# Earlier norms, a key projection in two halves, and output-weight chunks packed by GpSimd in a gated cross-attention block

### What is the reference?

```python
def attention(latents, context):          # per batch: 128 + 128 keys, 16 heads, 4 KV heads, HD = 96
    hidden = concat([context, latents], axis=1)
    q = latents @ Wq.T; k = hidden @ Wk.T; v = hidden @ Wv.T
    attn = softmax(q k^T / sqrt(96)); out = attn v
    return out @ Wo.T                     # Wo is (512, 1536)
x = x + tanh(g_xattn) * attention(layernorm(x), ctx)     # x, ctx: (8, 128, 512) f32
h = layernorm(x)
x = x + tanh(g_ffn) * ((silu(h @ Wg) * (h @ Wu)) @ Wd)    # Wg, Wu (512, 1376), Wd (1376, 512) from 4 bits
```

### Which lines change?

The context is loaded and transposed ahead of x, the first key product is done in two halves (C on the context's tokens, J on x's tokens, N = 256 each, in place of one K with N = 512), and the first norm (l, a) stands between them. The warm-up has 10 transposes in place of 24. Four times three GpSimd copies bring the output weight's head chunks together, so that each of the 12 o jobs is 4 transposes of 128 columns (48 in all, where 80 were); the first score product stands ahead of the o jobs. In the pairs L and A stand inside the value projection; in the last pair N0 and N1 do, and W0 comes earlier. Some feed-forward buffers have other places, and the context's next load is issued one block later than x's.

```diff
 PRO_STEPS = """
-    k0 H0 H1 H2 H3 k1 K0 k2 K1 q0 K2 q1 Q0.0 q2 Q0.1 v0 Q0.2 v1 v2 q3 q4 q5 z Q1.0
-    q6 q7 y Q1.1 Z q8 q9 q10 q11 o6 o7 o8 o9 o10 o11 Q1.2 S8 E8 R8 o0 o1 o2 S9 o3 o4 o5 E9""".split()
+    k0 H2 H3 l k1 C0 a H0 H1 k2 C1 C2 J0 q0 J1 q1 J2 q2 Q0.0 v0 Q0.1 v1 Q0.2 v2 q3 q4 q5 z Q1.0
+    q6 q7 y Q1.1 Z q8 q9 q10 q11 Q1.2 S8 o6 E8 R8 o7 o8 o9 o10 o11 o0 o1 o2 S9 o3 o4 o5 E9""".split()
 PAIR_STEPS = """
-    V0 V1 R1 V2 V3 L
-    P0 Q2.0 S2 D0 O0 A E2 R2 Q2.1
+    V0 V1 R1 L V2 V3 A
+    P0 Q2.0 S2 D0 O0 E2 R2 Q2.1
...
 LAST_STEPS = """
-    V0 V1 R1 V2 V3
-    P0 Q2.0 S2 D0 O0 E2 R2 Q2.1 N0
-    P1 Q2.2 S3 D1 O1 E3 Y0 R3 N1 T0
+    V0 V1 R1 V2 N0 V3 N1
+    P0 Q2.0 S2 D0 O0 E2 R2 Q2.1
+    P1 Q2.2 S3 D1 O1 E3 Y0 R3 W0 T0
     P2 Q3.0 Q3.1 Q3.2 S4 D2 O2 E4 Y1 R4 T1
-    P3 X0 X1 S5 O3 E5 Y2 R5 X2 X3 W0
+    P3 X0 X1 S5 O3 E5 Y2 R5 X2 X3
     P4 S6 g0 O4 E6 Y3 R6 W1
-    P5 S7 u0 O5 E7 Y4 R7 N2
+    P5 S7 u0 O5 E7 R7 Y4 N2
...
-WARM_UP = 24
+WARM_UP = 10
...
+        with ExitStack() as packed:
+            sbuf(packed, "room_packed", [P, room + DC * HEADS * HD + KV * QT * D])
+            wo_packed = sbuf(packed, "wo_packed", [P, KV, DC, P])
...
+            load_wk(0)
+            sp.dma_start(xin[:, 2:4, :], in_rows(ctx, 0)).then_inc(ctx_in, 16)
             for m in range(2):
                 sp.dma_start(xin[:, m], x[m]).then_inc(x_first[m], 16)
-            load_wk(0)
-            sp.dma_start(xin[:, 2:4, :], in_rows(ctx, 0)).then_inc(ctx_in, 16)
...
                         sp.wait_ge(ring_full, ring.done("H3"))
-                        load_next(i + 1)
+                        load_next_x(i + 1)
+                    if i + 2 < PAIRS and g == FIRST_BLOCK[i] + 6:
+                        load_next_ctx(i + 1)
...
+            def pack_wo(kv):
+                at = kv * GROUP * HD
+                head3 = at + QT * HD
+                nc.gpsimd.tensor_copy(wo_packed[:, kv, :, 0:HD], wo_raw[:, :, at + HD:at + 2 * HD])
+                nc.gpsimd.tensor_copy(wo_packed[:, kv, :, HD:P], wo_raw[:, :, head3 + TAIL_OF[1] * TAIL:head3 + (TAIL_OF[1] + 1) * TAIL]).then_inc(wo_moved, 1)
+                pool.wait_ge(wo_moved, 2 * (kv + 2) % (2 * KV) + 1)
+                nc.gpsimd.tensor_copy(wo_raw[:, :, at + HD:at + P], wo_raw[:, :, head3 + TAIL_OF[0] * TAIL:head3 + (TAIL_OF[0] + 1) * TAIL]).then_inc(wo_moved, 1)
+
+            pool.wait_ge(wo_in, 16)
+            pool.wait_ge(ring_full, Ring(-1).done("v2"))
+            for kv in (2, 3, 0, 1):
+                pack_wo(kv)
             follow(-1)
+            pool.wait_ge(ring_full, Ring(-1).done("o5"))
             gather(0)
...
-            layer_norm(0)
-            layer_norm_apply(0)
...
+                    elif job[0] in "CJ":
+                        cols = slice(int(job[1]) * P, (int(job[1]) + 1) * P)
+                        blocks = slice(2, 4) if job[0] == "C" else slice(0, 2)
+                        op = product(bank[:, 0:2 * TOK], lambda a, c: wkT[:, a, c, cols], lambda b, c: hT[:, b, c, blocks])
...
-                        pe.wait_ge(wo_in, 16)
+                        pe.wait_ge(wo_moved, 2 * (kv + 2) % (2 * KV) + 2)
+                        if j == 1:
+                            blocks = [wo_packed[:, kv, b] for b in range(DC)]
+                        else:
+                            at = (kv * GROUP + j) * HD
+                            blocks = [wo_raw[:, b, at:at + P] for b in range(DC)]
                         for b in range(DC):
-                            if j == QT - 1:
-                                at = (kv * GROUP + j) * HD
-                                op = nc.tensor.transpose(bank[:, b * P:(b + 1) * P], wo_raw[:, b, at:at + P], ident[:])
-                                continue
-                            at = (kv * GROUP + QT) * HD + TAIL_OF[j] * TAIL - HD
-                            nc.tensor.transpose(bank[:, b * P:(b + 1) * P], wo_raw[:, b, at:at + P], ident[:])
-                            at = (kv * GROUP + j) * HD
-                            op = nc.tensor.transpose(bank[0:HD, b * P:(b + 1) * P], wo_raw[:, b, at:at + HD], ident[:])
+                            op = nc.tensor.transpose(bank[:, b * P:(b + 1) * P], blocks[b], ident[:])
```

More of the change, by code:

```diff
@@ L101, in ring_jobs @@
 def ring_jobs(steps):
-    return [s for s in steps if s[0] in "VQHKOYXkvqogu"]
+    return [s for s in steps if s[0] in "VQHKCJOYXkvqogu"]
 def split_jobs(steps):
@@ L250, in build @@
         x2T = [sbuf(ffn, "x2T0", [P, 2, DC, 4 * TOK], F32R)]
-        wgu_tiles = gu_tiles(0, 4)
-        wgu10 = sbuf(ffn, "wgu10", [P, 2, 2, DC, P], F32R)
-        res_b = sbuf(ffn, "res_b", [P, 2, D])
         hidden = sbuf(ffn, "hidden", [P, 2, 2, 512], F32R)
@@ L256, in build @@
         st_d = sbuf(ffn, "st_d", [P, 2, D])
-        wgu_tiles += gu_tiles(4, 5)
+        wgu1_2 = gu_tiles(1, 3)
+        wgu10 = gu_tiles(10, 11)
+        res_b = sbuf(ffn, "res_b", [P, 2, D])
+        wgu_tiles = gu_tiles(0, 1) + wgu1_2
         res_a = sbuf(ffn, "res_a", [P, 2, D])
+        wgu_tiles += gu_tiles(3, 5)
         st_gu = sbuf(ffn, "st_gu", [P, 2, 2, DC, P])
@@ L262, in build @@
         wd = sbuf(ffn, "wd", [P, NT, 2, D], F32R)
-        wgu_tiles += gu_tiles(7, 10) + [wgu10]
+        wgu_tiles += gu_tiles(7, 10) + wgu10
         res = [res_a[:, 0], res_a[:, 1], res_b[:, 0], res_b[:, 1]]
@@ L273, in build @@
         small_in = sem("small_in")
+        wo_moved = sem("wo_moved")
         wo_stored = [sem("wo_stored0"), sem("wo_stored1")]
@@ L378, in store_wo, with load_next_x, load_next_ctx @@
                 sp.dma_start(wo_scratch[kv], woT[kv % 2][:].bitcast(F32)).then_inc(done, 16)
-            def load_next(i):
+            def load_next_x(i):
                 sp.dma_start(xin[:, 0:2, :], in_rows(x, i + 1)).then_inc(x_in, 16)
+            def load_next_ctx(i):
                 sp.dma_start(xin[:, 2:4, :], in_rows(ctx, i + 1)).then_inc(ctx_in, 16)
-            sp.wait_ge(ring_full, pro.done("H3"))
-            load_next(0)
+            sp.wait_ge(ring_full, pro.done("H1"))
+            load_next_x(0)
+            load_next_ctx(0)
             sp.wait_ge(z_chain, 2)
@@ L615, in evacuate @@
                     done, bank = ring.done(job), ring.bank(job)
-                    if job[0] == "K":
+                    if job[0] in "CJ":
+                        j, t = int(job[1]), int(job[0] == "C")
+                        high(done, bank, [kT[0:HD, HIGH, j].rearrange("p (b t s) -> p b t s", b=2, t=2)[:, :, t],
+                                          k3T[TAIL * j:TAIL * (j + 1), HIGH].rearrange("p (b t s) -> p b t s", b=2, t=2)[:, :, t]],
+                             2 * TOK, shape=(("p (b s) -> p b s",), {"b": 2}))
+                    elif job[0] == "K":
                         j = int(job[1])
@@ L859, in evacuate, with dst @@
                     done, bank = ring.high(job), ring.bank(job)
-                    if job[0] == "K":
+                    if job[0] in "CJ":
+                        j, t = int(job[1]), int(job[0] == "C")
+                        def dst(part):
+                            return [kT[0:HD, part, j].rearrange("p (b t s) -> p b t s", b=2, t=2)[:, :, t],
+                                    k3T[TAIL * j:TAIL * (j + 1), part].rearrange("p (b t s) -> p b t s", b=2, t=2)[:, :, t]]
+                        low(done, bank, dst(LOW), dst(HIGH), 2 * TOK, shape=(("p (b s) -> p b s",), {"b": 2}))
+                    elif job[0] == "K":
                         j = int(job[1])
@@ L952, in follow @@
                             indices(g + 2)
-                    elif step == "L":
+                    elif step in ("L", "l"):
                         layer_norm(i + 1)
-                    elif step == "A":
+                    elif step in ("A", "a"):
                         layer_norm_apply(i + 1)
@@ L1056, in project @@
                     needs = ["H0", "H1", "H2", "H3"] if job[0] == "K" or job[:2] in ("Q0", "Q1") else []
-                    if steps is PRO_STEPS and job[0] == "K":
+                    if job[0] in "CJ":
+                        needs = ["H2", "H3"] if job[0] == "C" else ["H0", "H1"]
                         needs.append(f"k{job[1]}")
@@ L1108, in scores @@
                     if u == UNITS:
-                        pe.wait_ge(ring_free, ring.done("K2"))
+                        pe.wait_ge(ring_free, ring.done("J2" if i < 0 else "K2"))
                     elif u == 2:
```

### What did one profiled run look like?

The page is one execution under the profiler, slowest core; times in us unless marked ns, Lnnn a source line. Parts: engine busy times, 40 slices in busy tenths (PEclk is TensorE's granted clock), DMA queues, the critical chain, the costliest instruction groups (busy, mean ns, idle before and its releaser), DMA issues.

```text
span 568.4 us, 8408 instructions
## 1 busy us (share of the span) xinstructions
PE 540.1 (95%) x3097; PEld 467.9 (82%) x3097; DVE 357.6 (63%) x701; ACT 265.6 (47%) x712; POOL 137.3 (24%) x199
## 2 busy tenths in 40 slices
PE   7979999999999799999999989899999999999997
PEld 6868988879988688988888978777888878888885
DVE  4687599796699677599966589658644324211112
ACT  3556467744567454476664365657233321111110
POOL 1001365352266332345531243230000000000000
PEclk9999999999999899999999989999999999999999
DMA  8978947865747774656735783331643101200001
GB/s 219 260 279 339 333 165 246 306 232 207 235 168 243 261 247 145 218 188 223 247 106 184 242 284 119 92 135 38 210 118 98 48 15 74 75 0 1 0 1 74
DMA packets 38550, 94.87 MB, mean 167 GB/s; under 512 B 4392, under 2 KB 14650, under 8 KB 36078
## 3 DMA queue, kind: packets, MB, share of 16 engines
q1 hardware_dynamic: 32494, 53.83, 29.2%
q10 hardware_dynamic: 2160, 23.59, 11.8%
q0 software_dynamic: 3856, 16.91, 8.7%
HBM read 75.32 MB, written 19.07 MB: 166 GB/s over the span
## 4 chain that ended last, share of the span: by engine, by line
PE 64%; DVE 21%; DMA 8%; ACT 4%; issue 2%; POOL 1%; SPq 0%; DVEq 0%; ACTq 0%; POOLq 0%
PE ps_ring L1049 16%; PE ps_ring L1020 11%; PE ps_scores L1020 10%; PE ps_ring L1155 6%; PE ps_pt L1193 5%; PE ps_ring L1193 5%; PE ps_ring L1142 5%; DMA wgu_scratch<-dq_q 4%; PE ps_scores L1122 4%; DMA dq_q<-_L_ffn_gate_qweight_dram 3%; DVE pT L939 3%; DVE oT L903 2%; DVE negmax L889 2%; DVE dq_q L811 2%; DVE q3T L748 1%
## 5 line engine op out<-in xcount | busy, mean ns | idle before, releaser
L518 POOL TENSOR_SCALAR probs<-probs,rsums 128x256 f32<-128x256 f32 x128 | 61.6, 495 | 114.0 <-DVE rsums L894 114.0
L1049 PE MATMUL ps_ring<-hT,wqT 128*128 128x256 f32 x576 | 76.8, 286 | 1.7 <-DVE wqT L747 1.7
L1049 PEld LDWEIGHTS ps_ring<-hT,wqT 128*128 128x128 f32 x576 | 72.1, 191 | 3.3 <-DVE wqT L747 2.1
L1155 PE MATMUL ps_ring<-woT,oT 128*128 128x512 f32 x288 | 73.3, 400 | 0.0
L1020 PE MATMUL ps_ring<-x2T,wgu 128*128 128x512 f32 (+1 forms) x288 | 67.9, 390 | 1.3 <-DVE wgu L840 1.3
L539 POOL TENSOR_TENSOR dq_q<-dq_q,dq_t 128x688 f32<-128x688 f32 (+2 forms) x27 | 40.8, 1512 | 102.5 <-DVE dq_q L811 102.5
L1155 PEld LDWEIGHTS ps_ring<-woT,oT 128*128 128x128 f32 x288 | 54.9, 193 | 12.4 <-issue 0.2
L1142 PE MATMUL ps_ring<-pT,v_sb 128*96 128x512 f32 x192 | 51.8, 405 | 13.4 <-DVE pT L939 13.4
L1020 PEld LDWEIGHTS ps_ring<-x2T,wgu 128*128 128x128 f32 (+1 forms) x288 | 53.1, 186 | 13.1 <-issue 1.5
L648 ACT ACTIVATE probs<-ps_scores,negmax 128x256 f32<-128x256 f32 x128 | 58.4, 468 | 8.2 <-DVE negmax L889 8.2
L1020 PE MATMUL ps_scores<-x2T,wgu 128*128 128x512 f32 (+1 forms) x240 | 56.4, 390 | 0.0
(11 more groups left out here) (117 smaller groups left out, 917.1 us busy)
## 6 DMA issues: line engine op xcount, KB each, us to landing
woT<-wo_scratch ACTq DMA_DIRECT2D x15, 1536.0 KB, 7.2
wo_scratch<-woT SPq DMA_DIRECT2D x4, 1536.0 KB, 6.7
wgu_scratch<-dq_q SPq DMA_DIRECT2D x16, 344.0 KB, 3.1
st_gu<-wgu_scratch SPq DMA_DIRECT2D x20, 256.0 KB, 4.5
wo_raw<-in_L_xattn_Wo_dram SPq DMA_DIRECT2D x1, 3072.0 KB, 15.9
dq_q<-_L_ffn_gate_qweight_dram SPq DMA_DIRECT2D x8, 344.0 KB, 4.3
dq_q<-in_L_ffn_up_qweight_dram SPq DMA_DIRECT2D x8, 344.0 KB, 3.9
dq_q<-_L_ffn_down_qweight_dram SPq DMA_DIRECT2D x10, 256.0 KB, 3.4
```

The source lines that it names most:

```text
L518: op = nc.gpsimd.tensor_scalar(probs[:, u % 2, h], probs[:, u % 2, h], rsums[:, u % 2, h:h + 1], 1.0, ALU.mult, ALU.mult)
L1049: op = nc.tensor.matmul(dst, stationary(a, c), moving(b, c), start=(c == 0 and n == 0), stop=(c == DC - 1 and n == len(PASSES) - 1))
L1155: op = nc.tensor.matmul(bank, oT[:, u % 2, pa, j], woT[u // 2 % 2][:, pb, j], start=(j == 0 and n == 0), stop=(j == QT - 1 and n == len(PA ...
```

### What were the times without the change?

| | before |
|---|---|
| runs, us | 571.01, 565.76, 571.21 |
| median | 571.01 |
| profiled execution's own time | 570.25 |
| its span | 568.4 |
| TensorE busy | 540.1 (95%) |
| VectorE busy | 357.6 (63%) |
| ScalarE busy | 265.6 (47%) |
| GpSimd busy | 137.3 (24%) |
| granted TensorE clock, mean | 0.993 |

### What was predicted before the run?

The prediction took the kernel to be bound by TensorE (95% busy) after the first 12 us; its terms, 1 + 3 + 3 + 0.5 = 7.5 us off 571.0, gave 563.5 us, range 557 to 569.5.

### What happened to the run time?

The edit cost 1.7% of the run time.

The changed kernel is slower: 577.89 us (median of 4 runs, 571.53 to 580.09) beside 569.68 us before (4 runs, 565.76 to 571.21). The ratio is 1.0166, with a 95% interval of 1.0109 to 1.0223. Timed again beside the experiments, the kernel before took 566.9 us (31 runs) and 566.4 us (18 runs), so 1.0166 is about 9.4 us. Ratios leave disturbed executions out, so a median may stand a little off its ratio.

A forecast was written before the change was run, and what follows sets the result against it.

The forecast's parts named there:

- the beginning: Prologue: with the context first, the first key product starts earlier; 1 us counted of the 3.9 us.
- the output weight: Output-weight stage: fewer transposes, and the earlier score product filling a 2.2 us wait; ScalarE limits it, 3 us counted.
- the norms in three pairs: First three pairs: norm work moved under the value projection shortens the chain by up to 1.8 us; 1 us counted each.
- the last pair: Last pair of the kernel: a gain of 0.5 us, given without working.
- the lower clock: Rival: shorter warm-up slows first key products while output-weight transposes await GpSimd; 4 us lost, 575 us; over 1% slower: 0.06.
- the first key product can start 3.9 us sooner: Prologue: without needing the norm of x, it starts near 7.5 us instead of 11.40 us; 1 us counted.
- The norm's wait: Prologue: the split product waits for the norm, two transposes and their VectorE evacuations, so only 1 us of 3.9 counts.
- 32 fewer transposes: Output-weight stage: transposes of 0.11 us each are taken away, worth 3.5 us of TensorE.
- GpSimd's copies start long before they are needed: Output-weight stage: GpSimd's twelve packing copies were said to start well ahead of their use; no size given.

### Why was the prediction wrong?

The forecast was 563.5 us, from four gains: 1 us at the beginning, 3 us from the output weight, 3 us from the norms in three pairs, 0.5 us in the last pair. The measured ratio is 1.0166, some 9.4 us slower. One of the four terms held.

**Main cause: the new beginning, 4.0 to 8.6 of the 9.4 us; most of the rest is the last pair's norms.** With the old beginning alone put back (x first, whole key products, 24 warm-up transposes) the kernel took 1.0015 of before in place of 1.0166, which is 8.6 us. With the last pair's norms alone put back it took 1.0065, which is 5.7 us, and with both 0.9994, 9.8 us in all. So the two overlap: after the norms, the old beginning is worth 4.0 us, and after the beginning, the norms 1.2 us. The timelines show where. The old beginning alone brings the first value products 5.4 us and those of the last pair 5.8 us sooner; a further 4.3 us are won inside the last pair, where VectorE then waits 3.7 us for late rows in place of 7.9. What is left, from 0.9994, is 1.8 us lost by the output weight with its job order (the intervals don't tell this from nothing), and a gain of 2.1 us (0.9963). The beginning has two parts.

The larger is TensorE's clock, which the sum priced at nothing. The changed kernel's ten warm-up transposes end at 3.9 us; then come four and eight transposes with idle times of 1.8 and 2.0 us behind them, and from about 9 us to 22 us the granted clock is 0.50, that is 1.2 of 2.4 GHz. Twelve key matmuls take 2.91 us where they take 1.66 us at the full clock. With 24 transposes and nothing else altered those matmuls took 1.66 us, the clock stayed at 1.00 through a wait of 2.75 us, the first query product started 4.4 us sooner, the last pair's value products 3.8 us sooner, and the ratio fell to 1.0083, by 4.7 us; here too a part is won in the last pair, whose rows land sooner. The prediction named the lower clock as the way to lose, with 4 us and a chance of 6%, but tied it to a wait for GpSimd's copies that the changed kernel doesn't have. It should have been in the sum: the diff took away 14 of the transposes that kept TensorE at work just where it also put new waits. The Trainium skill, "TensorE: Matmul & The Clock Gate", in "What's actually happening", says that the throttled state is the default and that activity releases it. The trace agrees: the first ten transposes take 0.24 us each, and eight soon after take 0.14 us each. It isn't so in every execution: in the profile with only the last pair's norms put back the same eight take 1.97 us, 0.25 us each.

The smaller part is the order: 3.9 us by the ratios, whose intervals overlap a little, and 3.2 us at the first query product with the same warm-up. The prediction's step was that the first key product can start 3.9 us sooner, near 7.5 us, and that 1 us of this remains after the wait for the norm. With the warm-up back the first half product starts at 9.49 us, only 1.9 us sooner than before: it follows the transposes of the second key weight, whose load stands behind x and the context in both orders but which the new order needs first (1.1 us of waiting). Then the transposes of x wait 2.75 us for the norm, which VectorE works between the key evacuations. The first query product starts at 24.3 us; with the old order it starts at 21.1 us. The norm's wait was named, but it costs more than the early start wins.

**The output weight: 3 us were expected, some 2 to 4 us were lost.** The step that failed is that 32 fewer transposes of 0.11 us are 3.5 us won. TensorE was 13.3 of 14.5 us busy in that stage, but it can't run ahead of the engines that empty its banks: in the changed kernel it waits three times, 3.5 us in all, for an evacuated bank of the transposed weight, where before it waited for none. One wait, 1.9 us, is behind the first exponentials, which ScalarE now works between the jobs; one, 1.4 us, is behind the stores of the first two weight groups, for which ScalarE stands 4.4 us (and 2.1 us more at the end), since the weight has only two buffers. The stage took 17.4 us in place of 14.5, but that difference is not the packing's alone: its clock was 0.81 on average in place of 1.00, and it fell first at the head of the stage, behind a wait of 2.24 us that the kernel before has too; the kernel without packing took 17.4 us as well in an execution in which its clock fell to 0.83. So the times decide: with the old job order, taking out the packing brought the kernel from 1.0026 to 0.9963. The step that GpSimd's copies start long before they are needed was wrong too: GpSimd waits for the tables' transfers first, and began to copy at 47.7 us, 3 us ahead of the first use. With the old job order TensorE waits 5.0 us for these copies instead.

**The norms in three pairs: 3 us expected, 2.1 us measured.** This term held. (The two rows that it was read from, 1.21 and 0.95 us, add up to 2.2 us, not to the 1.8 us named; the 1 us counted for a pair doesn't hang on it.) With the old beginning, last pair and output weight, so that little more than these norms remains of the change, the ratio is 0.9963. That the gain is the norms' and not that of the small moves left beside them is argued from TensorE's waits for the split probabilities, which are 2.6 us less in the three pairs, a single transfer wait left out. The 6.6 us that the two profiles show between the first and the last pair's value products is more than that, because the profiled execution of before had this wait of its own there.

**The last pair: 0.5 us expected, 1.2 to 5.7 us lost.** The prediction gave no working for this term; it carried over what works in the first pairs. There VectorE doesn't wait for the rows of x; here the rows are those of the earlier pairs' results, loaded only once the last pair begins. VectorE has them 11.6 and 17.6 us after the value products begin, when it should split the first probabilities. With the norms back, the longest wait of TensorE there fell from 7.9 to 2.1 us and the ratio from 1.0166 to 1.0065. On the old beginning the same move is worth 1.2 us only, which the intervals don't tell from nothing, so the losses don't add. The trace shows why in part: the rows land sooner, and VectorE waits 3.7 us for them in place of 7.9. In both profiles with ten warm-up transposes the transfers took a median of 10.7 us or more, in the six with 24 at most 6.5 us; whether the beginning does this, 300 us earlier, and how, stays open.

### What carries over to other kernels?

Work that seems to be filler on the busiest engine (warm-up, spare transposes) may be what keeps its clock: before taking it away, look at the idle times next to it and price the following products at half the clock, in the sum and not only as a rival. When an operation is moved earlier, look up when its input lands, not only whether its engine is free there. And a stage in which TensorE is 92% busy may still be paced by an evacuation or a store behind it: take away the work only if the next limit is known. When two parts of a change are put back, put back both as well: here each alone seemed to be worth 4.5 us more than it was beside the other.

### What did the runs show of the hardware?

In these records the granted clock can't be trusted before its first change. The kernel with only the last pair's norms put back shows 1.00 in all stretches of its first 40 us, yet there, at 5.91, 9.40 and 17.51 us:

```profile
5.91 1.97 PE L1139 MATMUL ps_ring<-ident,xin 128*128 128x128 f32 x8 [1.03 <-DMA xin<-in_ctx_dram]
...
9.40 2.91 PE L1086 MATMUL ps_ring<-hT,wkT 128*128 128x256 f32 x12
...
17.51 6.01 PE L1086 MATMUL ps_ring<-hT,wkT 128*128 128x256 f32 x36
```

Eight transposes take 1.97 us where they take 1.04 us with 24 in the warm-up. Twelve key matmuls take 2.91 us as at half the clock; the next 36 take 6.01 us, where three groups of twelve at the full clock take at most 5.0 us (1.68 us each). At the beginning the durations of equal matmuls are the better witness.

The clock falls after short idle times too, and not in every execution. In the profile of before, the output-weight stage follows a wait of 2.23 us and runs at 1.00, in 14.5 us. The kernel with only the earlier norms in the pairs has the same stage behind a wait of 2.24 us; in its profiled execution the stage ran at 0.83 on average and took 17.4 us. Five kernels have the last query product of the beginning behind this same wait of 2.24 us, and in their profiles its twelve matmuls take 1.70, 1.78, 2.12, 2.93 and 2.93 us. The fastest (old beginning and last pair's norms put back) and, for a slow one, the changed kernel at 46.16 us above:

```profile
40.38 1.70 PE L1086 MATMUL ps_ring<-hT,wqT 128*128 128x256 f32 x12 [2.24 <-DVE wqT L778]
```
